# Attention probabilities turned by VectorE block transposes and SBUF-to-SBUF transfers, in place of TensorE transposes

**Profiler page.** One profiled execution on the slowest core, in us unless ns is written; L12 is line 12 of the kernel. 1 busy time (PEld: TensorE's weight loads), 2 busy tenths in 40 slices (PEclk: granted clock), 3 DMA queues, 4 the chain that ended last, 5 costly groups with the idle time before them and its releaser, 6 DMA issues.

```text
span 1232.4 us, 28007 instructions
## 1 busy us (share of the span) xinstructions
PE 1208.4 (98%) x7872; PEld 1057.9 (86%) x7872; DVE 842.2 (68%) x2982; ACT 759.1 (62%) x2216; POOL 542.8 (44%) x1287
## 2 busy tenths in 40 slices
PE   6899999999999999999999999999999999999997
PEld 5788888888888888888888888888888888888886
DVE  7677666667766766766676667677667666666663
ACT  8566666666666666665666656666566666666643
POOL 5544444444444454445444444444444444454332
PEclk9999999999999999999999999999999999999999
DMA  5111111111111111111111111111111111111000
GB/s 158 36 46 48 41 40 50 44 38 53 40 40 40 53 38 40 48 45 40 38 53 40 40 43 51 38 49 45 40 40 46 46 40 42 52 41 33 29 20 33
DMA packets 44186, 55.51 MB, mean 45 GB/s; under 512 B 5504, under 2 KB 44160, under 8 KB 44160
## 3 DMA queue, kind: packets, MB, share of 16 engines
q1 hardware_dynamic: 44160, 55.20, 14.1%
HBM read 30.02 MB, written 25.17 MB: 45 GB/s over the span
## 4 chain that ended last, share of the span: by engine, by line
PE 95%; DVE 1%; issue 0%; ACT 0%; POOL 0%; DVEq 0%; ACTq 0%; POOLq 0%
PE ps_v L494 34%; PE ps_qk L494 32%; PE ps_sc L511 11%; PE ps_ctx L523 8%; PE ps_pT L602 7%; PE ps_hT L535 3%; DVE shared L658 0%; DVE cT_lo L669 0%; DVE cT_hi L667 0%; ACT shared L436 0%; POOL shared L402 0%; ACT shared L462 0%; DVE k_parts L692 0%; ACT k_parts L455 0%; DVE out_rows L711 0%
## 5 line engine op out<-in xcount | busy, mean ns | idle before, releaser
L436 ACT ACTIVATE shared<-shared,neg_max 128x128 f32<-128x128 f32 x768 | 298.2, 389 | 102.9 <-DVE neg_max L658 97.1
L371 POOL TENSOR_TENSOR rstd<-var_eps,minus_half 128x1 f32<-128x1 f32 x128 | 75.3, 588 | 569.5 <-DVE var_eps L648 569.5
L402 POOL TENSOR_SCALAR shared<-shared,inv_sum 128x128 f32<-128x128 f32 x768 | 269.4, 371 | 59.0 <-DVE inv_sum L677 53.1
L658 DVE CUSTOM_DVE_ANT_0 shared<-ps_sc,mask 128x128 f32<-128x128 f32 x768 | 172.5, 287 | 74.3 <-issue 72.9
L462 ACT ACTIVATE shared<-ps_pT 128x768 f32<-128x768 f32 x128 | 104.0, 813 | 115.1 <-PE ps_pT L602 115.1
L511 PE MATMUL ps_sc<-k_parts,q_parts 128*128 128x256 f32 x1152 | 169.0, 291 | 3.6 <-DVE k_parts L692 1.9
L494 PE MATMUL ps_qk<-hT_hi,w_hi 128*128 128x512 f32 x378 | 162.9, 431 | 2.8 <-DVE hT_lo L683 2.8
L494 PE MATMUL ps_qk<-hT_lo,w_hi 128*128 128x512 f32 x378 | 151.9, 402 | 0.0
L511 PEld LDWEIGHTS ps_sc<-k_parts,q_parts 128*128 128x128 f32 x1152 | 145.0, 190 | 6.8 <-issue 2.1
L692 DVE SCALAR_TENSOR_TENSOR k_parts<-ps_v,bias_qk,k_parts 64x512 fp32r<-64x512 f32 x124 | 93.1, 751 | 84.1 <-ACT k_parts L455 83.2
L494 PE MATMUL ps_qk<-hT_hi,w_lo 128*128 128x512 f32 x378 | 150.3, 398 | 0.0
(11 more groups left out here) (81 smaller groups left out, 2499.2 us busy)
## 6 DMA issues: line engine op xcount, KB each, us to landing
x_in<-in_x_dram SPq DMA_DIRECT2D x128, 192.0 KB, 2.4
out_dram<-out_rows SPq DMA_DIRECT2D x128, 192.0 KB, 1.9
adj_in<-in_adj_dram SPq DMA_DIRECT2D x32, 64.0 KB, 2.0
shared<-in_L_gnn_Wq_dram SPq DMA_DIRECT2D x1, 576.0 KB, 5.7
shared<-in_L_gnn_Wk_dram SPq DMA_DIRECT2D x1, 576.0 KB, 7.2
shared<-in_L_gnn_Wv_dram SPq DMA_DIRECT2D x1, 576.0 KB, 6.9
shared<-in_L_gnn_Wf_dram SPq DMA_DIRECT2D x1, 576.0 KB, 7.8
bv_rows<-in_L_gnn_bv_dram SPq DMA_DIRECT2D x1, 192.0 KB, 6.5
```

What stands on the lines that cost most here:

```text
L371: pool.tensor_tensor(rstd[:, r, :], var_eps[:, r, :], minus_half[:], ALU.pow).then_inc(rstd_done, 1)
L402: last = pool.tensor_scalar(probs_n[:, h, :], probs[:, h, :], inv_sum[:, h:h + 1], 1.0, ALU.mult, ALU.mult)
L436: last = act.activation(probs[:, h, :], neg_scores[:, h, :], ACT.Exp, bias=neg_max[:, h:h + 1], scale=-1.0, accum_out=row_sum[:, h:h + 1])
L658: dve.tensor_tensor_reduce(neg_scores[:, h, :], head_scores(h), mask[:, s % 2, :], -ROOT, 3.0e38, ALU.add, ALU.min, neg_max[:, h:h + 1]).t ...
```

**Old kernel.**

| What | Value |
|---|---|
| time, median of 3 runs | 1235.18 us (1234.29 to 1235.66) |
| the profiled execution: its span, which is its own time | 1232.4 us |
| TensorE matmuls busy (PE) | 1208.4 us, 98% |
| VectorE busy (DVE) | 842.2 us, 68% |
| ScalarE busy (ACT) | 759.1 us, 62% |
| GpSimd busy (POOL) | 542.8 us, 44% |
| DMA queue, share of 16 engines | 14.1%, 44160 packets |
| mean granted TensorE clock | 0.997 |

**Task.**

```python
h = jnp.maximum(_layernorm(x, axis=-1), 0.0)
# _L0_gnn_ref(h, Wq, bq, Wk, bk, Wv, bv, Wf, bf, adj):
q = _heads(seq_inputs @ Wq + bq)
k = _heads(seq_inputs @ Wk + bk)
v = _heads(seq_inputs @ Wv + bv)
scores = jnp.einsum('bhqd,bhkd->bhqk', q, k) / np.sqrt(HEAD_SIZE)
bias = jnp.where(graph_mask, 0.0, NEG)[:, None]
probs = jax.nn.softmax(scores + bias, axis=-1)
ctx = jnp.einsum('bhqk,bhkd->bhqd', probs, v)
ctx = ctx.transpose(0, 2, 1, 3).reshape(seq_inputs.shape[0], seq_inputs.shape[1], H)
return ctx @ Wf + bf
# result: x + _L0_gnn_ref(...)
```

**Change tried.** VectorE transposes the probabilities within 32x32 blocks into one buffer (`blocks`). SP then issues sixteen transfers a sample, 32 partitions by 768 bytes each, that put the blocks in their places in `pT`, which has two buffers. The transpose of a sample waits until all transfers of the sample before it have landed. TensorE's probability transposes and ScalarE's copy of them go. The context and the output projection run two samples behind instead of one, the leads of the early stages grow by one, and the loop has one more step. ScalarE makes the high part of the context, which VectorE made. The four PSUM banks that are freed or shared before become two for the query and key tiles, one for the values and one for the output. The masked scores, the exponentials and the normalised probabilities now share a buffer, which is doubled.

```diff
-LEAD_M = 11
-LEAD_N = 9
-LEAD_H = 8
+LEAD_M = 12
+LEAD_N = 10
+LEAD_H = 9
 LEAD_V = 1
-LEAD_X = 4
+LEAD_X = 5
+LAG_C = 2
...
-    AFTER, END = FIRST + RING * LOOPS, B + 1
+    AFTER, END = FIRST + RING * LOOPS, B + LAG_C
...
-        pieces = (V_RING * H, NH * P, NH * P, NH * P, 2 * NH * P)
+        pieces = (V_RING * H, 2 * NH * P, NH * P, 2 * NH * P)
         shared = sb("shared", [P, sum(pieces)])
         w_raw = shared[:, 0:4 * C * H].rearrange("p (w c n) -> p w c n", w=4, c=C)
-        views = [shared[:, sum(pieces[:i]):sum(pieces[:i + 1])] for i in range(5)]
+        views = [shared[:, sum(pieces[:i]):sum(pieces[:i + 1])] for i in range(4)]
         v_rows = views[0].rearrange("p (r n) -> p r n", r=V_RING)
-        neg_scores, probs, probs_n = [v.rearrange("p (h n) -> p h n", h=NH) for v in views[1:4]]
-        pT = views[4].rearrange("p (r h n) -> p r h n", r=2, h=NH)
+        probs = views[1].rearrange("p (r h n) -> p r h n", r=2, h=NH)
+        blocks = views[2]
+        pT = views[3].rearrange("p (r i h n) -> p r i h n", r=2, i=Q, h=NH)
...
-        ps_pT = psum("ps_pT", [P, 2, 512])
         ps_ctx = psum("ps_ctx", [P, 512])
         ps_hT = psum("ps_hT", [P, 512])
         ps_v = psum("ps_v", [P, 512])
-        ps_qk = psum("ps_qk", [P, 512])
+        ps_qk = [psum(f"ps_qk{i}", [P, 512]) for i in range(2)]
+        ps_out = psum("ps_out", [P, 512])
...
+        def tile_bank(t):
+            return ps_qk[t % 2]
...
+            def turn(it, s):
+                if not inside(it, s):
+                    return
+                r = s % 2
+                read, made = held(sp, count(it, s, plus=-1)), held(sp, count(it, s, plus=1))
+                wait(sp, ctx_ready, read)
+                sp.sem_inc(sp_passed)
+                wait(sp, blocks_ready, made)
+                for i in range(Q):
+                    for j in range(Q):
+                        sp.dma_start(pT[j * W:(j + 1) * W, r, i, :, :].rearrange("a h n -> a (h n)"),
+                                     blocks[i * W:(i + 1) * W, j * NH * W:(j + 1) * NH * W]).then_inc(pT_loaded[r], 16)
...
+                    turn(it, s + LEAD_T)
...
-                wait(pool, pT_ready, count(it, s))
                 wait(pool, inv_ready, count(it, s, plus=1))
                 pool.sem_inc(pool_passed)
                 for h in range(NH):
-                    last = pool.tensor_scalar(probs_n[:, h, :], probs[:, h, :], inv_sum[:, h:h + 1], 1.0,
+                    last = pool.tensor_scalar(probs[:, s % 2, h, :], probs[:, s % 2, h, :], inv_sum[:, h:h + 1], 1.0,
                                               ALU.mult, ALU.mult)
...
-            def drain_pT(it, s):
-                if not inside(it, s):
-                    return
-                wait(act, pT_ready, count(it, s, plus=1))
-                act.activation(pT[:, s % 2, :, :].rearrange("p (b h) n -> p b (h n)", b=2), ps_pT[:, :, 0:HALF * P],
-                               ACT.Copy).then_inc(pT_drained, 1)
+            def ctx_to_hi(it, s):
+                if not inside(it, s):
+                    return
+                r = s % 2
+                wait(act, proj_ready, count(it, s, plus=-1))
+                wait(act, ctx_ready, count(it, s, plus=1))
+                act.activation(cT_hi[:, r, :, :].rearrange("p c n -> p (c n)"), ps_ctx[:, 0:H], ACT.Copy).then_inc(cT_hi_ready, 1)
             def step(it, s):
-                if filled(it, s - 1):
-                    exps(it, s)
+                exps(it, s)
+                ctx_to_hi(it, s - LAG_C)
                 layer_norm(it, s + LEAD_N)
                 drain_qk(it, s)
                 hT_to_hi(it, s + LEAD_H)
-                if not filled(it, s):
-                    exps(it, s + 1)
-                drain_pT(it, s)
...
-                wait(pe, pT_drained, count(it, s, plus=1))
+                wait(pe, pT_loaded[s % 2], lap(it, s, 2) * (16 * Q * Q))
                 for h in range(NH):
                     o = D * (h % 2)
                     last = pe.matmul(ps_ctx[o:o + D, (h // 2) * P:(h // 2 + 1) * P],
-                                     v_rows[:, s % V_RING, h * D:(h + 1) * D], pT[:, s % 2, h, :],
+                                     v_rows[:, s % V_RING, h * D:(h + 1) * D], pT[:, s % 2, :, h, :],
                                      start=True, stop=True)
...
-            def transpose_probs(it, s):
-                if not inside(it, s):
-                    return
-                wait(pe, pT_drained, count(it, s))
-                wait(pe, probs_ready, count(it, s, plus=1))
-                for h in range(NH):
-                    c = (h % HALF) * P
-                    last = pe.transpose(ps_pT[:, h // HALF, c:c + P], probs_n[:, h, :], ident[:])
-                last.then_inc(pT_ready, 1)
...
+                else:
                     project_v(it, s + LEAD_V)
-                    context(it, s - 1)
+                    context(it, s - LAG_C)
                     project_qk(it, s)
                     transpose_h(it, s + LEAD_H)
-                    project_out(it, s - 1)
-                    transpose_probs(it, s)
...
-                wait(dve, ctx_ready, count(it, s, plus=1))
-                dve.tensor_copy(cT_hi[:, r, :, :].rearrange("p c n -> p (c n)"), ps_ctx[:, 0:H]).then_inc(cT_hi_ready, 1)
...
+            def turn_blocks(it, s):
+                if not inside(it, s):
+                    return
+                wait(dve, pT_loaded[(s + 1) % 2], lap(it, s - 1, 2) * (16 * Q * Q))
+                wait(dve, probs_ready, count(it, s, plus=1))
+                dve.transpose(blocks.rearrange("p (j h n) -> p h j n", j=Q, h=NH),
+                              probs[:, s % 2, :, :].rearrange("p h (j n) -> p h j n", j=Q)).then_inc(blocks_ready, 1)
...
+                else:
                     drain_v(it, s + LEAD_V)
                     invert_sums(it, s)
-                    split_context(it, s - 1)
+                    split_context(it, s - LAG_C)
                     qk_to_lo(it, s)
-                    residual(it, s - 1)
+                    turn_blocks(it, s)
                     hT_to_lo(it, s + LEAD_H)
+                    residual(it, s - LAG_C)
                     mask_and_max(it, s + 1)
-                else:
-                    invert_sums(it, s)
-                    mask_and_max(it, s + 1)
-                    split_context(it, s - 1)
-                    drain_v(it, s + LEAD_V)
-                    hT_to_lo(it, s + LEAD_H)
-                    residual(it, s - 1)
```

More of the change, by code:

```diff
@@ L55, in bass_preln_graph_attention @@
     N_RING = 4
+    Q = 4
+    W = P // Q
     TILES = 2 * C
@@ L165, in bass_preln_graph_attention @@
         probs_ready = sem("probs_ready")
-        pT_ready = sem("pT_ready")
-        pT_drained = sem("pT_drained")
+        blocks_ready = sem("blocks_ready")
+        pT_loaded = [sem(f"pT_loaded{i}") for i in range(2)]
         ctx_ready = sem("ctx_ready")
@@ L172, in bass_preln_graph_attention @@
         out_ready = sem("out_ready")
-        pool_passed, dve_passed = sem("pool_passed"), sem("dve_passed")
+        pool_passed, dve_passed, sp_passed = sem("pool_passed"), sem("dve_passed"), sem("sp_passed")
         adj_rows = adj
@@ L214, in group_tiles @@
         def group_tiles(it, s):
-            g = s // GROUP + 1
+            g = (s + 1) // GROUP + 1
             if isinstance(it, int) and not 0 <= g < B // GROUP:
                 return []
-            return [(t, it * (2 * TILES) + (g * TILES + t)) for t in SHARE[s % GROUP]]
+            return [(t, it * (2 * TILES) + (g * TILES + t)) for t in SHARE[(s + 1) % GROUP]]
         def hT_bank(it, s):
[L223 to L237, removed]
+            return ps_ctx if isinstance(it, int) and s < RING and s % 2 else ps_hT
+        def tile_bank(t):
+            return ps_qk[t % 2]
         def k_rows(e):
@@ L258, in tile_parts @@
             kind, c = TILE[t]
-            par = (s // GROUP + 1) % 2
+            par = ((s + 1) // GROUP + 1) % 2
             if kind == 0:
@@ L264, in hi_count @@
         def hi_count(it, s, t, n):
-            return it * (2 * HI_STEPS) + ((s // GROUP + 1) * HI_STEPS + sum(1 + kind for kind, _ in TILE[:t]) + n)
+            return it * (2 * HI_STEPS) + (((s + 1) // GROUP + 1) * HI_STEPS + sum(1 + kind for kind, _ in TILE[:t]) + n)
         def head_scores(h):
             return ps_sc[h // 4][:, h % 4 * P:h % 4 * P + P]
[L272 to L285, removed]
         block = ctx.enter_context(nc.Block())
@@ L290, in _ @@
         def _(sp):
-            LEAD = 13
+            LEAD = 15
             LEAD_ADJ = 2 * GROUP
+            LEAD_T = LAG_C + 1
             def at(it, s):
@@ L339, in _ @@
                 load_adj(0, s)
-            for s in range(RING, LEAD):
+            for s in range(RING, LEAD - LAG_C):
                 load_x(0, s)
+            for s in range(LEAD_T):
+                turn(0, s)
+                if s < LAG_C:
+                    load_x(0, s + LEAD - LAG_C)
```

(62 more changed lines are left out.)

**Predicted.** TensorE was taken as the bound: 1235 - 86 + 5 = 1154 us, against a transfer loop that at 0.39 us an issue gives 1186 us; the likeliest time was put between, at 1178 us, range 1146 to 1320 us.

**Outcome.** Change in run time: +33.4%.

The kernel with the change takes 1648.36 us (1647.77 to 1650.1) against 1235.42 us before, a ratio of 1.3344 with a 95% interval of 1.3324 to 1.3363: 413 us slower. The profiled execution spans 1648.3 us, 415.9 us more than the one before.

What follows compares the result with a forecast made beforehand.

Steps and rivals of the forecast that it cites:

- transpose + 15 issue intervals + landing + hand-overs: New loop outside TensorE through the single block buffer: 8.35 us at 0.35 us an issue, 9.85 at 0.45.
- the 8.7 us that it expected of TensorE's step: TensorE's step without the probability transposes: 0.67 us off about 9.4 us, if TensorE stays the bound.
- the transpose: VectorE's transpose of 768 elements, taken at twice the rate of 384-element operations: about 1.0 us.
- the landing: Landing of the last block transfer, 1.9 to 2.0 us after its issue; 1.9 used in the loop.
- the hand-overs: Hand-overs between engines in the new loop, put at 0.2 us.
- The issue interval: SP's time per block transfer issue: 0.35 us alone, 0.45 us in a row of four.
- the likeliest case: Issue interval 0.39 us, loop about 8.95 us, 1186 us; the estimate was placed between the two bounds, at 1178 us.
- the longer lag: One more step of lag, partly filled, estimated to give 5 us back.
- a transfer of 32 may be a little cheaper: SP's issue of a 32-partition transfer may cost slightly less than the 0.35 to 0.45 us seen for 128 partitions.
- the prediction's own case for the other side: Sixteen issues in a row cost 0.45 us each; the 9.85 us loop sets the step, 1301 us; slower overall 0.40.
- The gain on TensorE: Probability transposes, 7% of the chain, go: 86 us or 0.67 us a step, giving 1154 us with the lag.
- VectorE's wait of about 4 us at the transpose: VectorE works in order, so waiting at the transpose delays the context's low part and can hold TensorE; no size given.

**Why the prediction was wrong.**

**The main cause.** Turning the probabilities of one sample takes sixteen transfers from SBUF to SBUF, issued one after another by SP at 0.63 us each. With the landing of the last (1.81 us) and VectorE's transpose (0.99 us), which wait for one another because there is one block buffer, this makes a loop of 12.26 us a sample. A step was 9.26 us before. The difference over 127 steps is 380 us of the 416 us by which the profiled spans differ (413 us by the median times), and the other 36 us are a later first store, before which SP issues the transfers of three samples. With the same bytes in four transfers instead of sixteen, which leaves out the exchange between the partition groups, the kernel took 1176.86 us and the first store came 17 us later instead of 36; with thirty-two transfers, which leave out nothing, it took 2980.86 us.

**The loop was foreseen, its largest term was mis-sized.** The prediction built the step as transpose + 15 issue intervals + landing + hand-overs, and compared it with the 8.7 us that it expected of TensorE's step. That sum was the right one. Of its terms, the transpose was put at 1.0 us and measured 0.98; the landing at 1.9 and measured 1.8; the hand-overs at 0.2 and measured about 0.04. The issue interval was put at 0.35 to 0.45 us, 0.39 in the likeliest case, and measured 0.63. The formula with 0.63 gives 1.0 + 9.45 + 1.9 + 0.2 = 12.55 us and 1154 + 128 x 3.85 = 1647 us; measured were 1648.36. That it comes so near is luck: it puts 407 us of the difference into the steps and 5 us into the longer lag, and measured were 380 us and 36 us. The step that failed was to take the price of an issue from loads out of DRAM. That "a transfer of 32 may be a little cheaper" was wrong too: 16, 32 and 128 partitions cost 589, 590 and 595 ns, and 128 bytes a partition as much as 768 (590 ns).

**Why that price did not carry over.** When the sixteen transfers read x in DRAM instead, other numbers in the same count and size, the interval was 0.46 us, the loop 9.6 us and the kernel 1307.16 us. That is the prediction's own case for the other side (0.45 us an issue, 1301 us). So the intervals read from the start of the kernel before were right for DRAM sources in a row, and with the destination in SBUF a source in SBUF, too, adds 0.17 us to each issue. A source in SBUF alone was not dear: a lone store from SBUF to DRAM took 0.36 us to issue in the kernel before, where the first of a row from SBUF to SBUF took 0.52 us. Why the pair costs more is open. Even at the DRAM price the change would have lost: the likeliest case had leaned towards 0.35, the price of a lone issue, although the transfers come sixteen in a row.

**The gain on TensorE is real, but smaller than forecast.** The prediction gave 1154 us with TensorE as the bound: 0.67 us off a step and 5 us for the longer lag. With four transfers of 128 partitions instead of the sixteen TensorE was the bound again, and the step lost 0.58 us while the first store came 17 us later: 127 x 0.58 - 17 = 57 us, and the time was 1176.86 us. So about 11 us of the gap to 1154 come from the step and 12 us from the start. The step of 8.68 us met the predicted 8.7 by luck: the prediction started from 9.4 us a step, which was 9.26, and took too much off.

**The single buffer was a part, not the cause.** With two block buffers the transpose and the landing left the loop, and the time fell by 91 us to 1556.92 us; the sixteen issues with a store and a load took 11.44 us of SP by themselves in one step. VectorE's wait of about 4 us at the transpose, which the prediction named as a way to hold TensorE, is there (561 us over the span), and goes back to the same issues.

**Issuing and landing are separate costs.** A transfer of 24 KB landed 1.8 us after its issue began, and 0.59 us of that were SP's issuing. The landings overlapped from one transfer to the next; the issuing did not. The Trainium skill, DMA: Bandwidth & Descriptors, section "Anatomy of one DMA — SWDGE (gpsimd) path", gives for transfers that GpSimd issues a dispatch of about 50 ns and a small cost for descriptors, and puts most of a fixed 2 us into the completion. The total here is near it (1.8 us), but the 50 ns are no price for the hardware queue used here, where a transfer held SP for 0.33 to 0.59 us.

**What to carry to other kernels.**

Count the transfers that one step issues and multiply by the issue time of the same kind of transfer, with the same source and destination memory and in a row; this product binds when it passes the step of the busiest engine, however few bytes move and however idle the transfer engines are (22.2% here). One transfer over more partitions costs the issuing engine no more than one over few: sixteen of 32 partitions cost 10.0 us of issuing, four of 128 with the same bytes 2.4 us. Work taken off a bound engine is worth only the distance to the next loop, so the whole new loop, one buffer's round trip included, has to be summed with prices from the nearest rows, at their upper end.

**What the runs showed of the hardware that was not expected.**

An issue on SP took 0.33 us alone and 0.42 us in a row when it read DRAM and wrote SBUF, and 0.52 us at the head of a row and 0.59 us within it when it read SBUF and wrote SBUF, with some 0.04 us between issues. A store from SBUF to DRAM took 0.36 us alone. Neither partitions (16 to 128) nor bytes a partition (128 to 768) moved the SBUF-to-SBUF median by more than 6 ns.

TensorE's mean granted clock fell from 0.997 to 0.908 in the kernel after. Busy time by stretch (PE, PEld, DVE, ACT and POOL busy with their counts, then the granted clock, DMA share and GB/s) shows where:

```profile
809.80:815.60 5.80, 3.50 (x24) 2.63 (x24) 5.26 (x21) 3.49 (x15) 1.19 (x4) 1.00 0.30 88
815.60:820.00 4.40, 4.36 (x19) 4.39 (x20) 1.50 (x2) 1.66 (x3) 3.02 (x7) 0.61 0.15 39
820.00:824.00 4.00, 2.71 (x23) 2.19 (x22) 1.87 (x3) 0.00 (x0) 0.00 (x0) 1.00 0.38 117
```

After TensorE had waited 2.28 us for the low part of the context, its matmuls of 384 columns soon started every 0.32 us instead of every 0.17 to 0.18 us: TensorE was at the lower of its two levels (1.2 instead of 2.4 GHz) for a part of the output projection and the scores, and then back at 1.00. A wait of 2.05 us before the context product, at 809.86 us, was not followed by such a fall, so one wait does not say when it comes. The lower clock can have cost little here, since TensorE is 2% of the chain; with four transfers of 128 partitions in place of the sixteen, where TensorE works nearly without a pause, the mean was 0.996.
